# Leaving out the four filling matmuls ahead of the first probability transposes

**Profiler page.** One profiled execution on the slowest core, in us unless ns is written; L12 is line 12 of the kernel. 1 busy time (PEld: TensorE's weight loads), 2 busy tenths in 40 slices (PEclk: granted clock), 3 DMA queues, 4 the chain that ended last, 5 costly groups with the idle time before them and its releaser, 6 DMA issues.

```text
span 132.9 us, 1714 instructions; the slowest of 8 cores (131.6 to 132.9 us)
## 1 busy us (share of the span) xinstructions
PE 103.5 (78%) x562; PEld 80.8 (61%) x562; DVE 96.2 (72%) x200; ACT 62.1 (47%) x145; POOL 49.8 (37%) x56
## 2 busy tenths in 40 slices
PE   0799940299955799885767848869999799999991
PEld 0468710178744789752556737657899686667780
DVE  0187999968999968999989996757993345852501
ACT  3445860374746894592212906629584102231510
POOL 8503979004599793668493831000000010000000
PEclk9999996558977757999999999995999999999999
DMA  4989999800000000000000699600000000000001
GB/s 99 225 276 290 349 341 326 311 17 0 2 0 2 5 0 0 0 2 0 0 5 0 208 309 309 259 5 0 0 2 0 5 0 0 0 0 0 0 0 39
DMA packets 2904, 11.26 MB, mean 85 GB/s; under 512 B 456, under 2 KB 968, under 8 KB 2512
## 3 DMA queue, kind: packets, MB, share of 16 engines
q1 hardware_dynamic: 2464, 10.70, 25.0%
q10 hardware_dynamic: 432, 0.47, 1.3%
HBM read 11.03 MB, written 0.13 MB: 84 GB/s over the span
## 4 chain that ended last, share of the span: by engine, by line
PE 43%; DVE 34%; DMA 7%; issue 6%; POOL 6%; ACT 2%; SPq 1%; DVEq 0%; POOLq 0%
PE ps L1236 9%; DVE arena L719 7%; DMA row<-in_rows 7%; PE ps L1168 5%; PE ps L992 5%; PE ps L1223 5%; PE ps L1058 4%; DVE arena L914 3%; PE ps L1157 3%; DVE sp L670 3%; PE ps L1071 2%; DVE zh L886 2%; DVE sp_m L666 2%; PE ps L1036 2%; PE ps L1060 1%
## 5 line engine op out<-in xcount | busy, mean ns | idle before, releaser
L474 ACT ACTIVATE arena<-dt_sb,negA 128x255 f32<-128x255 f32 x32 | 14.3, 498 | 16.3 <-DVE arena L719 9.7
L719 DVE TENSOR_TENSOR_SCAN arena<-arena,ps 128x512 f32<-128x512 f32 x16 | 19.0, 1207 | 3.2 <-PE ps L1058 2.3
L350 POOL TENSOR_TENSOR pb<-arena,csb 128x256 f32<-128x256 f32 x16 | 14.2, 888 | 14.5 <-DVE arena L719 11.9
L357 POOL TENSOR_TENSOR lr<-lv,mhalf 128x1 f32<-128x1 f32 x3 | 1.9, 627 | 31.8 <-DVE lv L628 31.8
L1071 PE MATMUL ps<-pb,cst 128*128 128x256 f32 x32 | 11.8, 459 | 2.3 <-POOL pb L350 2.2
L992 PE MATMUL ps<-cst 128*128 128x256 f32 x48 | 13.1, 422 | 0.0
L1236 PE MATMUL ps<-arena,xT 128*128 128x352 f32 x40 | 12.6, 461 | 0.0
L1058 PEld LDWEIGHTS ps<-diag,duT 128*128 128x128 f32 x64 | 11.4, 255 | 0.8
L1058 PE MATMUL ps<-diag,duT 128*128 128x128 f32 x64 | 11.8, 345 | 0.0
L992 PEld LDWEIGHTS ps<-cst 128*128 128x128 f32 x48 | 9.8, 212 | 1.6
L1236 PEld LDWEIGHTS ps<-arena,xT 128*128 128x128 f32 x40 | 7.4, 190 | 3.4
(11 more groups left out here) (208 smaller groups left out, 232.6 us busy)
## 6 DMA issues: line engine op xcount, KB each, us to landing
arena<-in_w SPq DMA_DIRECT2D x2, 1760.0 KB, 11.4
w2s<-in_w SPq DMA_DIRECT2D x1, 1792.0 KB, 18.7
arena<-in_w_gu SPq DMA_DIRECT2D x3, 512.0 KB, 9.8
arena<-in_w_dn SPq DMA_DIRECT2D x1, 768.0 KB, 13.9
kv_bias<-in_kvb SPq DMA_DIRECT2D x1, 640.0 KB, 11.6
wq<-in_w_q SPq DMA_DIRECT2D x1, 384.0 KB, 14.4
row<-in_rows SPq DMA_DIRECT2D x1, 342.0 KB, 8.7
st_in<-in_start SPq DMA_DIRECT2D x1, 286.5 KB, 3.5
```

What stands on the lines that cost most here:

```text
L350: g.tensor_tensor(pb[:, n % 3], hb[:, n % 3, :, L - OWN:], c, ALU.mult).then_inc(sem["p"], 1)
L474: a.activation(dA[:, n % 3, e, 1:L], dt_sb[:, e, 1:L], ACT.Exp, scale=negA[:, e, n:n + 1]).then_inc(sem["dA"], 1)
L719: v.tensor_tensor_scan(flat(hb[:, n % 3]), flat(dA[:, n % 3]), ps[:, DBU[n % 3], :], 0.0, ALU.mult, ALU.add).then_inc(sem["h"], 1)
```

**Timings so far.**

| quantity | value |
|---|---|
| time, median of 3 runs | 135.87 us (135.68 to 136.33) |
| the profiled execution's own time | 134.69 us |
| its span on the slowest core, core 3 | 132.9 us |
| spans of all cores | 131.6 to 132.9 us |
| span of core 7 | 132.8 us |
| mean granted TensorE clock, cores 0 to 7 | 0.909 to 0.922 |
| TensorE matmuls busy (core 3) | 103.5 us, 78% |
| VectorE busy | 96.2 us, 72% |
| ScalarE busy | 62.1 us, 47% |
| all filling matmuls, L992 | 13.1 us busy, 48 records, two for each matmul |

**Task.**

```python
def _attn(q, k, v):
    s = jnp.einsum('bhqd,bhkd->bhqk', q, k) * SCALE
    p = jax.nn.softmax(s, axis=-1)
    return jnp.einsum('bhqk,bhkd->bhqd', p, v)
...
ctx = _attn(qT, k.transpose(0, 2, 1, 3), v.transpose(0, 2, 1, 3))
...
ctx_dca = _attn(qT, k_dca.transpose(0, 2, 1, 3), v_dca.transpose(0, 2, 1, 3))
...
ctx = ctx + DCA_WEIGHT * ctx_dca
return ctx @ Wo + bo
```

**Change tried.** One constant goes from 4 to 0. It is the number of filling matmuls between the scores of group 1 and the transposes of group 0; the other places keep theirs.

```diff
-W_DT, W_F, W_Q, W_S, W_T, W_M = 0, 5, 6, 0, 4, 6
+W_DT, W_F, W_Q, W_S, W_T, W_M = 0, 5, 6, 0, 0, 6
```

**Effect.** The edit cost 6.2% of the run time.

The kernel became slower: 145.38 us (median of 4 runs, 144.15 to 146.62) against 136.09 us, a ratio of 1.062 with a 95% interval of 1.055 to 1.069. The profiled execution took 144.15 us.

What follows compares the result with a forecast made beforehand. Cores 3 and 7 were taken as bounds: core 3 ending 0.5 to 0.8 us later, core 7 losing about 1.0 us (1.7 less some 0.6 of waits). The forecast was 136.8 us, between 135.6 and 138.0 us.

Steps and rivals of the forecast that it cites:

- Step 1: Filling before group 0's transposes: without it core 3 starts them 1.8 us earlier, worth 0.9 us; core 7 gains nothing.
- Step 2: Between 89 and 92 us core 7, left with under 1 us of matmuls, can lose its full clock.
- Step 3: At the transposes: another 3.4 us at low clock loses core 3 1.7 us; a slow stretch costs core 7 about 1.0.
- Rival: the gap: Ahead of the transposes: the pause does the damage, any work filling it serves; raised with the experiments, no chance given.
- Step 4: Kernel's end: cores 3 and 7, spans 132.9 and 132.8 us, are the bounds; gain 0.1 or 0.2 us at most.

**Why the prediction was wrong.**

The change was forecast to cost 0.9 us of 135.9, with 138.0 us as the upper bound; it cost 9.3 us (145.38 against 136.09 us), a ratio of 1.062 (1.055 to 1.069).

**The main cause.** Without the filling, TensorE's granted clock falls to 0.50 (1.2 GHz) around the first transposes and stays down for 6.9 to 27.3 us, where it had been down for 3.5 us at most. What follows is almost all transposes and products of 68 columns, which keep TensorE busy but stream too few columns to win the clock back soon. On six cores it came back in the middle of them, on the two slowest only behind the output projection. On the slowest core the work from the first transposes to the output projection took 23.23 us instead of 12.83, which is 10.4 of the 10.6 us that this core lost. With the products widened from 68 to 128 columns, and nothing else added to the changed kernel, the slow stretch was 6.9 us at most, and the time 137.5 us, a ratio of 1.008 (1.006 to 1.011).

**Step 1, the filling costs time on some cores: right.** It was said that core 3 could begin its transposes 1.8 us earlier and core 7 could gain nothing. Core 3 began them 2.48 us behind the scores, where it had been 4.18, so 1.7 us earlier. On core 7 they began 2.60 us behind the scores, where it had been 2.50: no gain, as they had waited for ScalarE before as well.

**Step 2, the clock falls on more cores: right in number, by luck on core 7.** It was said that core 7 would lose its full clock, as its matmuls would be sparser where the filling had been. Before, five of eight cores were slow at this place; after, all eight, core 7 for 17.0 us. But on core 7 the clock fell at 87.88 us, 0.2 us into the scores and ahead of the place of the filling, so the missing filling did not cause that fall. On cores 0, 1 and 4 it fell about 1.7 us behind the start of the scores, where the filling had been; there the reason given fits, though no run took it apart.

**Step 3, how long it stays down: this is the step that failed.** The prediction put it as "another such stretch of 3.4 us", and so lost at most 1.7 us on core 3, which was to end 0.5 to 0.8 us later, and about 1.0 us on core 7. That made 6.8 us at half clock on core 3 and 3.4 us on core 7; they had 13.7 and 17.0 us, and core 0, which the prediction did not look at, 27.3 us. From the start of the scores to the output projection core 3 took 3.9 us longer and core 7 took 6.5 us longer; the rest of their change in span lies ahead of the scores. For the length it gave only that TensorE was busy throughout the slow stretch in the kernel before, where the clock came back; that it would be busy throughout again behind the first transposes was left unsaid. Busy it was: core 0 shows 7.70 of 7.70 us and 8.00 of 8.00 us at a clock of 0.50. But the busy time of the records was the wrong column to read. What had kept TensorE busy in the slow stretch before were matmuls of 256 columns; what kept it busy now were, but for the scores of two groups, transposes and matmuls of 68.

The Trainium skill, "TensorE: Matmul & The Clock Gate", section "What's actually happening", says that activity releases the throttle. The traces agree only if activity is not read as the busy time of the profile. The Trainium skill, "TensorE: Matmul & The Clock Gate", section "Part 4: PE-mode transpose", says that a transpose does not count as busy in the same way. No run here took the transposes alone; but on core 0, 24 records of products without a transpose among them, 5.23 us long, did not bring the clock back either.

**Rival: the gap.** That it is only the pause ahead of the transposes was ruled out. With eight matmuls of 68 columns in place of the four of 256, and so no pause, the kernel took 143.25 us, a ratio of 1.045 (1.040 to 1.049), and on one core the clock stayed down for 17.0 us with TensorE busy in all of them. With the four of 256 columns put back behind the scores of group 2, and the pause of 1.73 us left as it was, the slow stretch was 6.9 us at most on every core, and the time 139.17 us, a ratio of 1.021 (1.016 to 1.026).

**Step 4, which core sets the end: wrong.** The prediction took cores 3 and 7 as the bounds, since they were slowest before. There each core had one slow stretch of 3.4 us between 79 and 93 us, and the spans lay within 1.3 us. Now the length of the last one differs from core to core, from 6.9 to 27.3 us in one execution, and the slowest of eight is the kernel's time: core 1 ended at 133.6 us and core 0 at 142.4. A mean of the cores would have shown 138.3 us, from the spans, against 132.3 before.

What stays open: how much of the effect belongs to the transposes and how much to the products, and why the slow stretches have different lengths on cores that do the same work. That they depend on how the clock's changes lie against the work is not shown: on cores 0 and 1 the clock fell 1.67 and 1.73 us behind the start of the scores, and the stretches were 27.3 and 6.9 us long.

**What to carry to other kernels.**

Before a filling matmul is taken out, look at what runs behind it, not only at what waits beside it: if that is transposes and narrow matmuls, a clock that falls once may stay down for all of it, as on two of eight cores here. Judge a stretch by how many columns it streams as well as by its busy share, and on every core. Where a matmul's record lasts as long with more columns (275 ns for 68 and for 128 here), widening the useful ones is a cheap way to get the clock back sooner, and needs no filling; here it came within 0.8% of the kernel with the filling.

**What the runs showed of the hardware that was not expected.**

The same instructions ran at either clock, each for long, with TensorE busy throughout. These are the stretches of core 0, in the kernel before and in the changed one; both hold the same number of matmul records. The first begins with the first transposes, the second with the scores that follow them:

```profile
91.40:102.00 10.60, 10.60 (x96) 9.87 (x95) 7.33 (x24) 6.74 (x20) 0.00 (x0) 1.00 0.00 1
```

```profile
92.30:112.00 19.70, 19.70 (x96) 18.90 (x96) 7.38 (x24) 6.32 (x19) 0.00 (x0) 0.50 0.00 0
```

Ninety-six records took 10.60 us at 1.00 and 19.70 us at 0.50, and neither clock changed in that time. Work that goes along with a full clock is thus not always enough to win it back. That the same work streams about half as many columns in a microsecond at half clock would explain it, but no run shows that this is the reason. On the other cores work of the same kind did win it back, as on core 1 after 6.9 us.

At half clock a group of eight product records took 1.61 us in the chain of waits, where it took 0.84 us in that of the kernel before at full clock. This is a link of the chain of core 0 in the changed kernel: start, duration, engine, output and line.

```profile
100.10 1.61 PE ps L1168 x8
```
